# Two-layer transformer block on one core: order of the first gate block's steps, of GpSimd's weighing, and of the layer-1 loads

### Which function is being tuned?

```python
x = x + attention0(xn) + experts0(xn)          # layer 0
xn = layernorm(x)
probs = softmax(xn @ Wr + br)                  # 8 experts
sorted_idx = argsort(-probs)
mask = cumsum(probs sorted) < 0.8; mask[..., 0] = True
gate = probs * mask put back in order
h = relu(einsum('bth,ehf->betf', xn, W1) + b1)
y = einsum('betf,efh->beth', h, W2) + b2
x = x + retention(xn) + einsum('bte,beth->bth', gate, y)
```

### Which lines change?

On GpSimd the subtraction `low_w1(1)` goes behind `put_ones(0)`, `add_bias(0)` and `less_max(0)`; `centre(2)` goes from unit 0 to ahead of `order_probs(0)`; and in odd windows `weigh_probs` goes to the start of its unit, ahead of `gate_later` and the rest. On ScalarE `put_gate(2)` goes behind the first hidden unit, so that `exponentials(0)` comes ahead of both. On VectorE `gate_sum(0)` and `compare(0)` come ahead of both `put_state` calls and of `put_values(2)`, and the latter and `put_state(1)` go behind the first unit's split. The constants and first weights of layer 1 are loaded at slot 62 in place of 60. No instruction is added or removed.

```diff
-RETURNS = 60
+RETURNS = 62
@@ GpSimd
             low_w1(0)
             centre(1)
             values(0)
-            low_w1(1)
             put_ones(0)
             add_bias(0)
             less_max(0)
+            low_w1(1)
             values(1)
             weigh_probs(0)
+            centre(2)
             order_probs(0)
 
             def unit(n):
 
                 w, p = divmod(n, WINDOW)
+                if p == 1 and w % 2 == 1 and (w + 1) // 2 < NB:
+                    weigh_probs((w + 1) // 2)
                 if n < E * FC:
                     for e in range(2, E):
-                        if n == (0, 2, 6, 12, 16, 20)[e - 2]:
+                        if e >= 3 and n == (2, 6, 12, 16, 20)[e - 3]:
                             centre(e)
@@
                 if w % 2 == 1 and j < NB:
-                    if p == 1:
-                        weigh_probs(j)
                     if p == 4:
                         order_probs(j)
@@ ScalarE
             normalise(3, 1)
-            put_gate(2)
             exponentials(0)
 
             def unit(n):
 
                 w, p = divmod(n, WINDOW)
                 hidden_unit(n)
+                if n == 0:
+                    put_gate(2)
@@ VectorE
             low_x(2)
             gate_max(0)
+            low_w2(0)
+            gate_sum(0)
+            compare(0)
             put_state(0)
-            low_w2(0)
-            put_values(2)
-            gate_sum(0)
-            put_state(1)
-            compare(0)
 
             def unit(n):
 
                 w, p = divmod(n, WINDOW)
                 split_unit(n)
+                if n == 0:
+                    put_values(2)
+                    put_state(1)
```

### What does the profiler show before the change?

How to read it: one execution, slowest core, us unless ns; L and a number is a source line. 1 busy time by engine, 2 the same in 40 slices (tenths; PEclk the granted TensorE clock), 3 DMA queues, 4 the chain that set the end, 5 groups by cost and what they waited for, 6 DMA issues and landing times.

```text
span 769.6 us, 17290 instructions
## 1 busy us (share of the span) xinstructions
PE 715.8 (93%) x6124; PEld 525.0 (68%) x6124; DVE 558.4 (73%) x1151; ACT 440.2 (57%) x821; POOL 351.2 (46%) x498
## 2 busy tenths in 40 slices
PE   5787888998899967989999999999999999999997
PEld 4643455557655535768777777777787787787775
DVE  6878987885688944778776776776776776776674
ACT  5746665775567764764555555555555555554442
POOL 3765653883758865476224224223233233233222
PEclk9999999999999987999999999999999999999999
DMA  6974655431144441460210410310400400310310
GB/s 190 266 229 141 183 162 187 150 106 33 65 124 123 123 128 56 138 155 11 83 28 3 97 28 2 97 29 2 96 29 3 96 29 7 92 29 19 80 42 14
DMA packets 64243, 66.82 MB, mean 87 GB/s; under 512 B 6816, under 2 KB 42272, under 8 KB 64160
## 3 DMA queue, kind: packets, MB, share of 16 engines
q1 hardware_dynamic: 62560, 63.35, 28.8%
q0 software_dynamic: 1024, 2.12, 1.0%
q10 hardware_dynamic: 576, 0.27, 0.1%
HBM read 47.57 MB, written 17.99 MB: 85 GB/s over the span
## 4 chain that ended last, share of the span: by engine, by line
PE 74%; DVE 9%; POOL 6%; issue 4%; ACT 3%; DMA 3%; SPq 1%; POOLq 0%; DVEq 0%; ACTq 0%
PE ps L1894 26%; PE ps L2107 23%; DVE m L1350 3%; PE ps L2014 2%; PE ps L1713 2%; PE ps L1809 2%; POOL probs L696 2%; POOL x L679 2%; PE ps L1962 2%; PE ps L1927 1%; PE ps L1723 1%; PE ps L1719 1%; PE ps L2025 1%; PE ps L2032 1%; PE ps L2060 1%
## 5 line engine op out<-in xcount | busy, mean ns | idle before, releaser
L1063 ACT ACTIVATE f_h<-ps 128x512 fp32r<-128x512 f32 x256 | 152.7, 597 | 200.5 <-PE ps L1894 197.3
L1568 DVE SCALAR_TENSOR_TENSOR f_l<-ps,f_h 128x512 fp32r<-128x512 f32 x256 | 175.9, 689 | 120.4 <-ACT f_h L1063 119.7
L1894 PE MATMUL ps<-x_hl,w_h 128*128 128x512 f32 x512 | 194.0, 399 | 6.2 <-DVE f_l L1568 4.5
L829 POOL TENSOR_TENSOR acc<-acc,yt 128x512 f32<-128x512 f32 x56 | 72.0, 1286 | 195.7 <-DVE yt L1585 195.4
L1894 PEld LDWEIGHTS ps<-x_hl,w_h 128*128 128x128 f32 x512 | 97.3, 190 | 31.0 <-DVE f_l L1568 5.4
L971 ACT ACTIVATE probs<-ps 128x1536 f32<-128x1536 f32 x64 | 92.9, 1451 | 35.6 <-PE ps L1732 35.0
L2107 PE MATMUL ps<-f_h,w_h 128*128 128x512 f32 x256 | 106.6, 417 | 0.0
L696 POOL TENSOR_SCALAR_AFFINE_SELECT probs<-probs 128x512 f32<-128x512 f32 x128 | 79.6, 646 | 57.5 <-ACT probs L971 57.2
L2107 PE MATMUL ps<-f_l,w_h 128*128 128x512 f32 x256 | 100.9, 394 | 1.9 <-DVE f_l L1568 1.9
L1894 PE MATMUL ps<-x_hl,w_l 128*128 128x512 f32 x256 | 102.2, 399 | 0.0
L2107 PE MATMUL ps<-f_h,w_l 128*128 128x512 f32 x256 | 101.9, 398 | 0.0
(11 more groups left out here) (234 smaller groups left out, 1341.8 us busy)
## 6 DMA issues: line engine op xcount, KB each, us to landing
gate_b<-gate_rows SPq DMA_DIRECT2D x64, 256.0 KB, 3.6
qk_parts<-qk_p SPq DMA_DIRECT2D x16, 512.0 KB, 3.7
k_st<-qk_parts SPq DMA_DIRECT2D x64, 96.0 KB
q_st<-qk_parts SPq DMA_DIRECT2D x64, 96.0 KB
y_tok<-zero SPq DMA_DIRECT2D x8, 512.0 KB, 2.9
w_raw<-in_w_e SPq DMA_DIRECT2D x16, 256.0 KB, 3.1
x_rows<-xn_rows SPq DMA_DIRECT2D x8, 260.0 KB, 3.6
w_up<-in_w_up SPq DMA_DIRECT2D x8, 256.0 KB, 2.8
```

Of the source, the lines that this page charges most:

```text
L829: nc.gpsimd.tensor_tensor(acc[:, j % 2, :], acc[:, j % 2, :], yt[:, i % 3, :], ALU.add).then_inc(summed, 1)
L1063: nc.scalar.activation(r32(f_h[:, n % 4, :]), ps[:, n % 3, :], ACT.Relu).then_inc(f_hi, 1)
L1568: nc.vector.scalar_tensor_tensor(out=r32(f_l[:, n % 4, :]), in0=ps[:, n % 3, :], scalar=0.0, in1=f_h[:, n % 4, :], op0=ALU.max, op1=ALU.su ...
L1894: last = nc.tensor.matmul(dst, r32(lhs[i]), r32(rhs[j]), start=(k == 0), stop=(k == 2))
```

### How long did it take before?

| | before |
|---|---|
| median of 3 runs | 770.11 us (768.96 to 772.45) |
| profiled execution, own time | 771.3 us |
| profiled execution, span | 769.6 us |
| mean granted TensorE clock | 0.982 |
| busy share PE, DVE, ACT, POOL | 93%, 73%, 57%, 46% |

### Faster or slower?

The edit saved 1.1% of the run time.

| | before | changed |
|---|---|---|
| median of 5 runs | 771.49 us (768.96 to 775.17) | 763.75 us (760.28 to 765.70) |
| profiled execution, own time | 771.3 us | 761.0 us |
| profiled execution, span | 769.6 us | 759.3 us |
| mean granted clock of the profiled execution | 0.982 | 0.993 |

The ratio is 0.9888 with a 95% interval of 0.9851 to 0.9925: faster by 1.1%, or 7.7 us by the medians. The forecast was 760.0 us in a range of 756.5 to 766.0. The changed kernel's five executions took 760.3, 761.0, 763.8, 764.6 and 765.7 us; the first two had a mean granted clock of 0.993, the others 0.983 to 0.985.

A forecast was written before the change was run, and what follows sets the result against it. The prediction took TensorE, busy 93% of the span in steady layer 1, as the bound, with gains only where it idles: 2.4 + 4 + 3 + 1, about 10 us, giving 760.0 us, range 756.5 to 766.0.

The forecast's parts named there:

- The three places: Stretches where TensorE stands idle: the end of layer 0, the entry to the expert units, and unit 17.
- The loads: End of layer 0: with loads two units later the last maxima's transfer goes out about 3 us earlier; about 2.4 us off.
- the forecast way to a slower kernel: Layer-1 weights, some 3 us later, delay every unit; GpSimd's order only moves the wait; about 774 us, chance of slower 0.03.
- The entry: Entry to expert units: gates' small steps done during TensorE's first units, hidden unit 0 up to 1.2 us earlier; 4 us.
- The weighing: Unit 17: GpSimd weighing the second block's probabilities first frees some 3 us of TensorE's 1.95 and 1.46 us losses.
- The clock: TensorE's granted clock dips after each gap; fewer gaps may return another 1 us.
- The base: In steady layer 1 TensorE is busy 93% of the span, and nothing in the change shortens that.
- the fear that the waits would only move on: Part of the slower case: GpSimd's new order only moves the wait; with late layer-1 weights about 774 us, chance of slower 0.03.

### Why was the prediction right, and which terms were off?

**The main cause.** The change shortens or removes waits of TensorE at four places between 270 and 345 us (2.25 us for the last maxima, 1.68 ahead of the first hidden unit, 3.07 for f_l, the low part of a hidden activation, ahead of the fourth, 1.95 and 1.46 for f_l at the second block's gates), and TensorE's granted clock, which was 0.50 behind some of those waits, falls less. In the profiled executions, from the third last exponentials of layer 0 on, 11.8 us came off (10.3 in the spans, since layer 0 ran 1.5 us longer in the changed kernel's, where the clock was 0.57 from 62 to 66 us and 1.00 in the kernel before). Of these, the lower clock accounts for about 4.6, an estimate from how much less the same work kept TensorE busy: 1.5 us between the first and the fourth hidden unit (5.48 to 4.01), 1.6 up to the first output product (3.60 to 2.00), 0.9 in the stretch of the weighing (7.96 to 7.06), and 0.7 in the stretch behind it (23.49 to 22.82). For the first two there is a run: with matmuls of no use in the wait of the kernel before, the same two stretches took 7.09 and 2.00 us instead of 8.55 and 3.60 in the profiled execution. The rest, some 7.2 us, is shorter waiting. By the medians of five runs each the kernel went from 771.49 to 763.75 us.

**What was right and what was luck.** The three places and the reason of each wait were the ones forecast. The total came nearer than its terms did: the waits were forecast at 2.4 + 4 + 3 = 9.4 us and gave 7.2, and the clock, forecast at 1, gave 4.6 in the profiled execution, so two errors cancelled in part, and that is luck.

**The loads: 2.4 us forecast, 1.8 in the trace and 1.9 by the medians when tried alone (772.1 to 770.2).** The mechanism was the one read: the transfer of the last maxima stood behind eight load issues, and the loads two slots later did not come too late, the forecast way to a slower kernel (GpSimd's first use of them, at 279.96 us, followed the step before it without a wait). The size missed two steps. ScalarE was taken to be free at 275.02 us, but a copy of 0.38 us still followed the exponentials and it was free at 275.30, so 2.28 us was the most to be had. And the last exponentials were reckoned to start as soon as ScalarE was free, but their scores come from TensorE, and they still wait 0.45 us and the ones before them 0.84.

**The entry: 4 us forecast, 5.45 in the profiled executions from the last exponentials to the first output product (29.07 to 23.62), but 3.1 of these are the clock's and only 2.4 shorter waits; 3.2 by the medians when tried alone (772.1 to 768.9).** That the first hidden unit would start up to 1.2 us earlier came true (1.3). The step that failed was that TensorE's wait ahead of the fourth hidden unit would go altogether. It shrank from 3.07 to 2.02 us, half of what is left being a comparison on VectorE that took 1.48 us instead of 0.42 beside a 1.28 us subtraction of GpSimd, the centring of a weight that the change itself puts there. With the new order on ScalarE and VectorE alone there was no wait at that place, the comparison took 0.42 us, and the kernel took 767.0 us against 771.9: those two engines' order carries most of the entry's gain. The Trainium skill, SBUF — State Buffer, section "🔬 SBUF: two separate sides", says that a VectorE operation with two SBUF inputs and a GpSimd operation that reads SBUF take turns at one pair of ports for a whole instruction, whichever starts first. The trace agrees: the subtraction started at 296.25 us and the comparison, which reads SBUF twice, at 296.33, and it took 1.48 us instead of 0.42.

**The weighing: 3 us forecast, 3.1 us less waiting of TensorE in the profiled executions (3.41 to 0.35), and 4.0 us by the medians when tried alone (772.1 to 768.1).** The reading held: VectorE's comparison stood behind a small GpSimd step that stood behind two gatings waiting for a transfer. GpSimd was busy there but did not keep the gain.

**The clock: 1 us forecast, about 4.6 in the profiled execution.** This is the term that was mis-sized. It was reckoned as a remainder, though the kernel before had the number: a stretch of 3.60 us at a granted clock of 0.50, fully busy, is some 1.8 us by itself, an estimate (1.6 were measured). Nor does the clock dip after each gap, as the prediction had it: behind the 1.95 us wait of the kernel before the next matmuls took 0.50 and 0.39 us, behind the 1.46 us wait 0.79 and 0.63. It also isn't the same in every execution. The changed kernel took 760.3 and 761.0 us at a mean clock of 0.993, and 763.8 to 765.7 us at 0.983 to 0.985. With the remaining 2 us wait filled by nine matmuls of no use all four executions took 760.5 to 761.2 us, though nothing behind the wait could start sooner. So the forecast 760.0 us is nearly met by the executions that keep the clock, and the median of 763.75 us lies among those that don't; it is 2.75 us above the profiled execution, so there, by an estimate, some 1.9 of the 4.6 us are left. The Trainium skill, TensorE: Matmul & The Clock Gate, section "🔬 Part 1: The HAM clock gate (the "warmup" mystery)", says of the matmuls at a kernel's start that how many run at the lower clock varies from run to run of the same kernel. The runs here show the like behind a wait in the middle: of ten executions of the kernel with the entry's order alone eight had a mean clock of 0.978 to 0.984 and two 0.992.

**What was given back.** From the first output product to the second window's scores nothing was gained (27.65 and 27.72 us), though TensorE's clock rose from 0.97 to 1.00; VectorE is busy 24.15 us of it instead of 20.90. That VectorE is the bound there is only read from the profile. With matmuls filling the 3.07 us wait of the kernel before, the clock stayed at 1.00 and some 3.1 us came off up to the first output product in the profiled execution, but a new 1.73 us wait for f_l lengthened the next stretch by 1.1 us, and by the medians the kernel took 771.6 against 772.1 us: filling the wait, with no wait shortened, was worth nothing that could be measured there, and why the median kept none of it is open.

**The base.** That TensorE is busy 93% in steady layer 1 was a misreading: 93% is its share of the whole span. In the kernel before it is busy 418.33 of the last 423.93 us, 98.7%, so even less was to be had there than the prediction took.

**The sum.** 10 us forecast, 7.7 by the medians and 10.3 in the profiled executions. The loads, the entry and the weighing tried alone gave 0.28, 0.47 and 0.46%, together 1.2%, beside 1.1% for the whole: within the intervals the gains add up, and the fear that the waits would only move on did not come true for the change as a whole.

### What carries over to other kernels?

At the join of two stages, list the waits of the bounding engine, and for each ask which small step on another engine stands in program order behind something slower that it does not need: a transfer behind eight load issues, a 0.24 us multiplication behind a wait for a transfer, a table load behind an unrelated activation. Price the clock with them, by the busy stretches behind each wait that run at half clock; here it was, by an estimate, about 40% of the profiled gain. Where a short wait can't be removed, filling it with matmuls of no use may be worth it, and has to be tried: the changed kernel's median went from 763.75 (five executions) to 760.74 us (four) with it, the kernel before kept its time.

### What did the runs show of the hardware that was not expected?

- Behind waits of TensorE of nearly the same length its granted clock was 0.50 once and 1.00 once: 1.98 us in the kernel with the entry's order alone, 2.02 us in the changed one. Behind a wait of 1.46 us at the same matmul it was 0.50 in the kernel before, and 1.00 once its earlier wait was filled. Ten executions of the kernel with the entry's order alone fell into 767.1 to 770.8 us (mean clock 0.978 to 0.984) and 763.2 to 763.9 us (0.992).
- Nine 512-column matmuls, 2.12 us in all, in the changed kernel's remaining wait held the clock at 1.00 behind it in the profiled execution, and the spread of the executions was 0.7 us (four) instead of 5.4 (five).
- A small VectorE step stretched several times beside GpSimd: from 0.42 to 1.48 us for a 128x256 comparison of two SBUF inputs beside a 1.28 us subtraction.
